# Four chained cross-attention layers on eight cores: the first loads cut into quarters on two DMA queues, and the last tile normalised behind the last products

## The chip, the cores and the metric

The kernel runs on the 8 cores of one Trainium2 chip, one batch element to a core. Nothing is exchanged between the cores. The metric is the device time in microseconds (us) of the slowest core. The time before is 200.83 us, the median of 3 runs (199.97 to 202.79).

## What is computed

Four cross-attention layers follow each other. Each takes the state `x` (112 queries x 320 channels per core, 20 heads of 16) and a context of 375 tokens x 512 channels, which all layers share. Cut to what matters, a layer is:

```
q = heads(x @ Wq)                          # 112 x 320
k, v = heads(text @ Wk), heads(text @ Wv)  # text and image tokens, own weights for each segment
out = softmax(q @ k.T / 4) @ v             # one softmax per segment, results added
small = softmax(q @ k_small.T / 4 + extra) @ v_small   # a few further tokens, layers 0, 1 and 3
x = (out + small) @ Wo + b + x
```

In layers 0 and 2 the first 77 tokens are one softmax segment and the rest another; in layers 1 and 3 there is one. In layer 1 `extra` is a mask made from four boxes. In layer 3 `extra` is the cosine between the attention-weighted text and the few further tokens; the norm it needs comes from products of the probabilities with a Gram matrix of the context.

## The kernel before

All work of a core is written as one list of steps per engine: TensorE (PE), VectorE (DVE), ScalarE (ACT), GpSimd (POOL) and SyncE (SP, which issues nearly all loads). A planner, the class `Plan` and `make_plan` (L224 to L566), makes the lists while the program is built. Each step has an engine, a duration, the steps it comes after and, for loads, a time on one shared DMA line. `order` walks through time: among the steps that can begin within `SLACK` of the earliest one it takes the step with the longest way to the end, to which the table `AHEAD` adds a number for each kind and layer. The result, `ORDER`, only fixes the order on each engine; at run time every engine executes its list strictly in order and waits on semaphores. A step whose input is late holds up everything behind it on its engine.

The start is this. SP issues the first half of the context (`CTX[0]`, two of four chunks of 128 channels) and of the key weight `L0_kip`, then `x`, the constants and the query weight `WQ`, then the other halves, then further weights (`load_first`, L794; the planner's `first`, L306 to L310). DVE clears the accumulators and signals `zeroed`. PE makes the keys of layer 0: `piece_part` plans, `piece` (L869) executes three key tiles; before, each had two parts over the main tokens (one for each half) and a third over the 77 text tokens with the weight `L0_k`. All first parts come before all second parts. The query products `Q` (`queries`, L956) need `x` and `WQ`. Value pieces (`VT`, `V`) follow.

ACT and POOL build selection matrices from the constants. POOL's fixed queue behind that (from L1676 on) is: the key selection, the load of the segments, the value pads, the loads of `bias`, `boxes` and `spatial`. PE then selects heads of queries and keys (`qs`, `ks`); DVE and ACT copy the selected keys to `k_packed` (`kcp`), and the score products `s` read those. DVE also makes the box mask for layer 1 (`mask`, `box_mask` at L1454); the planner knows only that it comes after the last key tile of layer 0, not that it waits for `boxes`. In later layers the keys are packed by DMA from SP (`kp`).

At the end of layer 3, PE multiplies halved probabilities with the Gram matrix (`g`), DVE multiplies the result with the probabilities (`z`, L1610), PE sums these (`N`, L1182), and with the heads `H` (L1200) DVE forms the norms (`n1`), which a chain over ACT and DVE turns into the small softmax (`P`, `pc`) and the last projection (`ys`). Beside that, `pv` sums the values, ACT copies them (`oc`), DVE normalises each tile (`nm`, L1496) and PE projects it (`y`). For layers under 3 POOL finishes some tiles.

Of the kernel before, what the change touches and what calls it, by code (L numbers as in the profile page):

```python
# [116 lines left out]
def ip_parts(p):  # L117

    kind, l, i = p
    if kind == "K" and l == 0:  # L120
        return 2
    return 4 if kind in ("K", "V", "VT", "X", "G") else 1
# [63 lines left out]
SAME, CROSS, LANDING = 0.05, 0.29, 1.71  # L186
SLACK = 0.132
ACT_US, DVE_US, POOL_US, PE_US = 0.16, 0.06, 0.26, 0.03
# [19 lines left out]
def us_pool(columns):  # L208
# [3 lines left out]
AHEAD = {  # L212
# [8 lines left out]
}  # L221
# [71 lines left out]
def make_plan():  # L293
# [10 lines left out]
    mb = 655360 / 270e3  # L304
    half = 711680 / 270e3
    add("SP", "first", 0, 0, 1.6, [], half, "load")  # L306
    add("SP", "x", 0, 0, 0.5, [], 0.6, "load")
    add("SP", "const", 0, 0, 0.5, [], 0.5, "load")
    add("SP", "WQ", 0, 0, 0.5, [], 1.9, "load")
    add("SP", "first", 0, 1, 0.9, [], half, "load")  # L310
    add("SP", "W", 0, "L0_k", 1.1, [], 655360 / 270e3, "load")
# [29 lines left out]
    def piece_part(p, part):  # L341
# [6 lines left out]
        if nth > 2 and PIECES[nth - 2][0] == "G":  # L348
            free.append(("gl",) + PIECES[nth - 2][1:])
        loads = [("W", SMALL_LAYER.get(name[:2], int(name[1])), name)  # L350
                 for name in piece_weights(p) if name != "L0_kip"]
        context = ("ctx", 1, 0) if l else ("first", 0, min(part, 1) if kind == "K" else 1)
        each = NCK // ip_parts(p)
# [31 lines left out]
    def piece_done(p):  # L385
# [3 lines left out]
        if kind == "K":  # L389
# [5 lines left out]
            if i and l:  # L395
                for r in range(3):
                    add("SP", "kp", l, 3 * i + r, 1.3, [made[KPARTS[r]], past("kcp", l - 1, PAIRS - 1),
                                                            past("b", l - 2, CHUNKS - 1)], 0.5, "kp")
        elif kind == "V" or kind == "VT":
# [22 lines left out]
    def front(l):  # L422
        if l:
            add("SP", "WQ", l, 0, 0.7, [("Q", l - 1, 0)], 0.6 * mb, "WQ")
            names = [n for n, _ in LOADS if n.startswith(f"L{l}")] + SMALL_W[l]
            for name in names:
                load_weight(name)
            if l == 3:
                add("SP", "WU", l, 0, 0.7, [("wl", SPLIT.index("L3_k"), 0)], 0.6 * mb, "WU")
            add("SP", "WO", l, 0, 4.0, [("y", l - 1, LAST)], 0.75 * mb, "WO")  # L430
        if l == 3:
            add("POOL", "sqi", 3, 0, 0.3, [("ctx", 1, 0)])
        if l == 0:
            tiles = [("K", 0, i) for i in range(NT)]
            for part in range(3):
                for p in tiles:
                    piece_part(p, part)
            for p in tiles:
                piece_done(p)
        for p in layer_pieces(l):  # L440
            if p[0] == "K" and l == 0:
                continue
            if p == ("V", 0, 0):
                load_weight("S0_v")
                load_weight("S1_v")
                add("SP", "WO", 0, 0, 4.0, [], 0.75 * mb, "load")
            piece(p)

    def back(l):
# [23 lines left out]
        for g in range(GROUPS):  # L473
# [17 lines left out]
            if g == TILES[n][-1]:  # L491
# [7 lines left out]
                else:  # L499
                    us = 2.1 if pooled else 2.4 if both else 1.5  # L500
                add("DVE", "nm", l, n, us, [("oc", l, n), past("nq", l, n - 2), ("nq", l, n - 1) if TWO[l] and n == LAST else None])
                if pooled:
                    add("POOL", "nq", l, n, 4 * us_pool(SQ) + 0.2 if TWO[l] else us_pool(SQ), [("nm", l, n)])
            if l == 3:
# [17 lines left out]
                else:  # L522
                    for i in range(NT):
                        k = NT * g + i
                        add("DVE", "z", l, k, us_dve(448), [("g", l, NT * g + 2), ("p2", l, k), ("N", l, g - 2)])
                        add("PE", "N", l, g + i, 0.45, [("z", l, k), ("pv", l, LAST)])
        last_mx = ("mx", l, H - 1)
# [41 lines left out]
def build(nc, ins, out_t):  # L569
    with ExitStack() as ctx:  # L570
# [89 lines left out]
        wou_in = [sem(f"wou_in{l}") for l in range(LAYERS)]  # L660
        ctx_in = [sem(f"ctx_in{k}") for k in range(2)]
        ctx_half_in, kip_half_in = sem("ctx_half_in"), sem("kip_half_in")
        x_in, const_in, seg_in, bias_in, boxes_in, spatial_in = [sem(n + "_in") for n in
# [116 lines left out]
        def _(sp):  # L780
# [9 lines left out]
            def load_context():  # L790
                for ks in (slice(0, 2), slice(2, 4)):
                    sp.dma_start(CTX[1][:, ks, :], ins["ctx1"][:, ks, :]).then_inc(ctx_in[1], 16)

            def load_first(half):  # L794
                ks = slice(2 * half, 2 * half + 2)
                sp.dma_start(CTX[0][:, ks, :], ins["ctx0"][:, ks, :]).then_inc((ctx_in[0], ctx_half_in)[half], 16)
                sp.dma_start(W[:, SLOT["L0_kip"], ks, :], ins["L0_kip"][:, ks, :]).then_inc((w_in["L0_kip"], kip_half_in)[half], 16)

# [63 lines left out]
        def _(pe):  # L862
            mm = nc.tensor.matmul

            def weight(name):
                pe.wait_ge(w_in[name], 16 if name == "L0_kip" else 32)
                return W[:, SLOT[name], :, :]

            def piece(nth, part):  # L869
# [5 lines left out]
                if part == 0:  # L875
                    if split_piece(p):
                        pe.wait_ge(c_low, 1)
                        pe.wait_ge(c_pad, 1)
                    else:
                        pe.wait_ge(ctx_in[1 if l else 0], 32 if l else 16)  # L880
                    if nth > 2:
# [8 lines left out]
                each = NCK // ip_parts(p)  # L890
                if l == 0 and part * each == 2:
                    pe.wait_ge(ctx_half_in, 16)
                    pe.wait_ge(kip_half_in, 16)
                chunks = range(each * part, each * part + each)
# [357 lines left out]
        def _(act):  # L1252
            def copy(dst, src, scale=1.0):
                return nc.scalar.activation(dst, src, ACT.Copy, scale=scale)  # L1254


            act.wait_ge(zeroed, 1)
# [103 lines left out]
            for kind, l, n in ORDER["ACT"]:  # L1361
# [6 lines left out]
                elif kind == "ch":  # L1368
                    act.wait_ge(ctx_in[1], 32)
                    copy(CTS[:, 0, :, 0:T], CTX[1][:, :, :]).then_inc(c_high, 1)  # L1370
# [303 lines left out]
        def _(pool):  # L1674
# [93 lines left out]
            for kind, l, n in ORDER["POOL"]:  # L1768
# [22 lines left out]
                elif kind == "sqi":  # L1791
                    pool.wait_ge(ctx_in[1], 32)
                    ip = CTX[1][:, :, T - 4:T]
                    g_.tensor_tensor(SQI[:, :, :], ip, ip, ALU.mult).then_inc(sqi_ready, 1)
# [88 lines left out]
```

## Time and profile before

| what | before |
|---|---|
| median of 3 runs | 200.83 us |
| the profiled execution, its time | 200.46 us |
| its span, first to last instruction, slowest core | 198.5 us (core 3) |
| spans of all cores | 192.6 to 198.5 us |
| PE busy on the slowest core | 182.5 us |

The span is what one execution shows from its first to its last instruction on a core; the time has some 2 us around it. Engine shares are averages over stages with different limits, so the stages are read one by one, in order of time. PE's busy time counts pipelined matmuls whose ends are modelled. The granted clock is in parts of full speed, 1.00 being 2.4 GHz and 0.50 being 1.2 GHz.

### The profile page before, as it was taken

The page shows a single profiled execution, that of the slowest core. Times are in us where ns is not written, and L with a number is a line of the kernel's source. Part 1 is how long each engine was busy: PE and PEld are TensorE (multiplying, and loading weights), DVE is VectorE, ACT ScalarE, POOL GpSimd, SP SyncE. Part 2 cuts the span into 40 slices and gives each one's busy share as a digit, 9 for nine tenths or more (in the row PEclk, how much of TensorE's full clock was granted, in tenths as well). Part 3 has the DMA queues.
Part 4 walks back from the last instruction along what each step waited for, and adds up shares of the span by engine and source line. Part 5 has one row for each costly group of instructions (what it writes and reads, how often), then busy time and mean ns, then how long its engine had stood idle before and what let it go on. Part 6 is the DMA issues. An engine that isn't in the chain of part 4 may idle for free.

```text
span 198.5 us, 4546 instructions; the slowest of 8 cores (192.6 to 198.5 us)
## 1 busy us (share of the span) xinstructions
PE 182.5 (92%) x1637; PEld 158.2 (80%) x1637; DVE 115.2 (58%) x324; ACT 110.1 (55%) x270; POOL 73.3 (37%) x119
## 2 busy tenths in 40 slices
PE   0699979997999999979999999999999999999993
PEld 0488758676989975768889999999899689788882
DVE  6201368768457226647662488664528975499851
ACT  2406537678751066578733598855148998671040
POOL 8993007018762001476101515033000589980000
PEclk9999999999699999988999999999999999999965
DMA  6999899359823936970292450670040000000001
GB/s 169 235 305 298 224 262 355 117 144 292 270 87 92 221 89 140 250 290 3 70 162 63 109 193 0 132 143 23 5 94 3 0 0 3 3 3 0 0 0 29
DMA packets 12337, 24.23 MB, mean 122 GB/s; under 512 B 2480, under 2 KB 4892, under 8 KB 12316
## 3 DMA queue, kind: packets, MB, share of 16 engines
q1 hardware_dynamic: 12156, 23.93, 43.2%
q0 software_dynamic: 160, 0.02, 1.0%
q8 instruction: 13, 0.21, 0.5%
q14 instruction: 8, 0.07, 0.1%
HBM read 19.41 MB, written 0.14 MB: 98 GB/s over the span
## 4 chain that ended last, share of the span: by engine, by line
PE 56%; DMA 11%; POOL 8%; SPq 8%; DVE 8%; issue 5%; ACT 2%; DVEq 0%; POOLq 0%
PE pieces L909 15%; PE scores L1021 7%; PE scores_t L1069 6%; PE o_acc L1092 5%; DMA boxes<-in_boxes 5%; DMA weights<-in_L_v 4%; POOL weights L699 3%; DMA constants<-in_constants 3%; SPq L827 2%; PE pieces L913 2%; PE misc L965 2%; PE pieces L924 2%; SPq L805 2%; SPq L829 2%; PE o_acc L1086 1%
## 5 line engine op out<-in xcount | busy, mean ns | idle before, releaser
L1493 DVE TENSOR_REDUCE neg_max<-scores 112x1 fp32r<-112x77 f32 (+2 forms) x120 | 44.2, 409 | 22.9 <-PE scores L1021 21.7
L1349 ACT ACTIVATE probs<-scores_t 128x448 f32<-128x448 f32 (+3 forms) x60 | 31.4, 537 | 6.0 <-PE scores_t L1069 5.8
L1021 PE MATMUL scores<-k_packed,q_packed 114*112 114x368 f32 (+2 forms) x80 | 29.6, 385 | 1.3 <-DVE k_packed L1487 1.1
L1772 POOL TENSOR_TENSOR parts<-weights,parts 128x320 fp32r<-128x320 f32 x24 | 20.2, 873 | 23.2 <-ACT parts L1254 23.2
L1069 PE MATMUL scores_t<-q_packed,k_packed 114*128 114x224 f32 (+3 forms) x120 | 23.7, 293 | 1.8 <-ACT probs L1349 1.7
L1069 PEld LDWEIGHTS scores_t<-q_packed,k_packed 114*128 114x128 f32 (+3 forms) x120 | 20.2, 192 | 3.9 <-ACT probs L1349 2.0
L909 PE MATMUL pieces<-parts,ctx_parts 128*128 128x320 f32 (+4 forms) x120 | 21.8, 316 | 0.0
L699 POOL TENSOR_TENSOR weights<-probs,parts 128x448 f32<-128x448 f32 (+1 forms) x12 | 13.5, 1151 | 19.4 <-ACT parts L1254 19.4
L913 PE MATMUL pieces<-ctx,weights 128*128 128x298 f32 (+1 forms) x40 | 14.0, 477 | 6.8 <-DMA weights<-in_L_kip 6.8
L1021 PEld LDWEIGHTS scores<-k_packed,q_packed 114*112 114x112 f32 x80 | 13.7, 175 | 6.7 <-issue 2.1
L909 PEld LDWEIGHTS pieces<-parts,ctx_parts 128*128 128x128 f32 (+4 forms) x120 | 17.8, 181 | 0.2 <-issue 0.2
L909 PE MATMUL pieces<-ctx_parts,parts 128*128 128x368 f32 (+1 forms) x72 | 16.4, 357 | 0.0
L1092 PE MATMUL o_acc<-probs,v 128*32 128x112 f32 (+3 forms) x480 | 15.5, 271 | 0.0
L1254 ACT ACTIVATE q_packed<-scores_t 50x224 fp32r<-50x224 f32 x40 | 13.7, 351 | 3.2 <-PE scores_t L980 2.1
L1151 PE MATMUL pieces<-parts,gram 128*128 128x448 f32 (+3 forms) x42 | 14.7, 378 | 0.4 <-issue 0.4
L1254 ACT ACTIVATE q_packed<-misc 2x224 fp32r<-2x224 f32 x40 | 13.8, 346 | 2.0 <-PE misc L1039 1.3
L913 PEld LDWEIGHTS pieces<-ctx,weights 128*128 128x128 f32 x40 | 7.9, 218 | 8.4 <-issue 6.8
L1092 PEld LDWEIGHTS o_acc<-probs,v 128*32 128x32 f32 (+3 forms) x480 | 12.5, 115 | 1.6 <-issue 1.6
L909 PEld LDWEIGHTS pieces<-ctx_parts,parts 128*128 128x128 f32 x72 | 12.6, 201 | 0.3 <-issue 0.3
L1643 DVE TENSOR_TENSOR q_parts<-misc,q_parts 128x336 fp32r<-128x336 f32 x4 | 2.0, 507 | 17.4 <-ACT q_parts L1254 17.4
L1618 DVE TENSOR_TENSOR weights<-pieces,weights 128x448 f32<-128x448 f32 (+1 forms) x14 | 8.5, 621 | 5.0 <-PE pieces L1151 3.3
L1719 POOL TENSOR_TENSOR small_k_heads<-small_k,constants 128x128 f32<-128x128 f32 (+3 forms) x6 | 1.7, 298 | 25.0 <-ACT small_v L1254 17.1
(194 smaller groups left out, 362.0 us busy)
## 6 DMA issues: line engine op xcount, KB each, us to landing
k_packed<-k_parts SPq DMA_DIRECT2D x18, 188.0 KB, 4.2
weights<-in_L_k SPq DMA_DIRECT2D x8, 320.0 KB, 6.8
weights<-in_L_v SPq DMA_DIRECT2D x8, 320.0 KB, 9.2
weights<-in_S_k SPq DMA_DIRECT2D x8, 320.0 KB, 9.7
weights<-in_S_v SPq DMA_DIRECT2D x8, 320.0 KB, 9.1
wq<-in_L_q SPq DMA_DIRECT2D x4, 480.0 KB, 5.7
ctx<-in_ctx SPq DMA_DIRECT2D x4, 375.0 KB, 11.3
weights<-in_L_kip SPq DMA_DIRECT2D x4, 320.0 KB, 4.4
```

The lines of the kernel that those rows point to most:

```text
L699: e.tensor_tensor(P2[g % 2][0:r, i, :], PT[(GROUPS * 3 + g) % 4][0:r, i, :], PTS[0:r, g % 2, i, :], ALU.subtract).then_inc(p_double[g in D ...
L909: last = mm(out, left, right, start=(k == 0 and n == 0), stop=(k == NCK - 1 and n == 2))
L913: last = mm(dst[:, t0:m], key_channels(w, k, i), ct[:, k, t0:m], start=(k == 0), stop=(k == NCK - 1))
L1021: mm(SB_[0:SQ, h % 2, 0:n], QP[0:XROWS, u, half, :], KP[l % 2][0:XROWS, u, 0:n], start=True, stop=True).then_inc(s_ready, 1)
L1069: last = mm(dst[:, t, :, :], KP[l % 2][0:XROWS, 2 * g + t, 128 * c:128 * c + r], QP[0:XROWS, 2 * g + t, :, :], start=True, stop=True)
L1092: last = mm(OT[32 * j:32 * j + 32, lo:lo + SQ], value_columns(VA[l % 2], c, GH * g + j)[0:r, :], PT[G % 4][0:r, c, j * SQ:(j + 1) * SQ], s ...
L1151: last = mm(dst[0:r, 0:GH * SQ], GM[0:rj, j, 128 * i:128 * i + r], PTS[0:rj, g % 2, j, :], start=start, stop=(stop and j > i))
L1254: return nc.scalar.activation(dst, src, ACT.Copy, scale=scale)
L1349: nc.scalar.activation(PT[G % 4][0:r, c, :], ST[0:r, n % 2, 0:GH * SQ], ACT.Exp, scale=SCALE).then_inc(exp_done, 1)
L1493: last = v.tensor_reduce(MX[:, h // GH, h % 2, h % GH // 2, s:s + 1], SB_[0:SQ, h % 2, t0:t1], AX.X, ALU.max, negate=True)
L1618: v.tensor_tensor(ZT[g % 2][0:r, i, :], gram_bank(k)[0:r, 0:GH * SQ], P2[g % 2][0:r, i, :], ALU.mult).then_inc(z_ready, 1)
L1772: last = g_.tensor_tensor(WS[:, l % 2, 1, k, :], W[:, SLOT[SPLIT[l]], k, :], WS[:, l % 2, 0, k, :], ALU.subtract)
```

## The change

The context and the weight `L0_kip` for layer 0 are loaded in quarters (one chunk of 128 channels each) in place of halves. The weight quarters go on SP's queue, ahead of `x`, the constants and `WQ`; the context quarters are issued by ACT, as the first thing it does. Quarter k of both counts on one semaphore, `first_in[k]`. The key tiles of layer 0 now have four main parts and the text part. In the planner, the steps `z` of the last group of layer 3 are put among those that the last `nm` comes after; the last `N` steps are priced at 0.8 in place of 0.45; the key packing is given a longer DMA time (2.2 and 0.9 in place of 0.5); `SLACK` is 0.088 in place of 0.132; and the table `AHEAD` is replaced as a whole.

```diff
-    if kind == "K" and l == 0:
-        return 2
     return 4 if kind in ("K", "V", "VT", "X", "G") else 1
...
-SLACK = 0.132
+SLACK = 0.088
...
 AHEAD = {
-    ("M", 0): 327, ("M", 2): 2, ("M", 3): 12.5, ("N", 3): 20.5, ("P", 0): 330.5, ("SS", 1): -1, ("SS", 3): 27,
...
+    ("H", 3): 15.5, ("M", 1): 84, ("M", 3): 153, ("N", 3): 15.5, ("SS", 0): 44, ("SS", 3): 224.5, ("b", 0): 40,
...
-    add("SP", "first", 0, 0, 1.6, [], half, "load")
+    quarter = 355840 / 270e3
+    add("SP", "first", 0, 0, 1.2, [], quarter, "load")
+    for k in range(1, 4):
+        add("SP", "first", 0, k, 0.5, [], quarter, "load")
     add("SP", "x", 0, 0, 0.5, [], 0.6, "load")
     add("SP", "const", 0, 0, 0.5, [], 0.5, "load")
     add("SP", "WQ", 0, 0, 0.5, [], 1.9, "load")
-    add("SP", "first", 0, 1, 0.9, [], half, "load")
...
-                                                            past("b", l - 2, CHUNKS - 1)], 0.5, "kp")
+                                                            past("b", l - 2, CHUNKS - 1)], (2.2, 0.9)[i - 1], "kp")
...
-            for part in range(3):
+            for part in range(5):
...
-                        add("PE", "N", l, g + i, 0.45, [("z", l, k), ("pv", l, LAST)])
+                        plan.steps[normal][3].append(("z", l, k))
+                        add("PE", "N", l, g + i, 0.8, [("z", l, k), ("pv", l, LAST)])
...
-            def load_first(half):
-                ks = slice(2 * half, 2 * half + 2)
-                sp.dma_start(CTX[0][:, ks, :], ins["ctx0"][:, ks, :]).then_inc((ctx_in[0], ctx_half_in)[half], 16)
-                sp.dma_start(W[:, SLOT["L0_kip"], ks, :], ins["L0_kip"][:, ks, :]).then_inc((w_in["L0_kip"], kip_half_in)[half], 16)
+            def load_first(k):
+
+                sp.dma_start(W[:, SLOT["L0_kip"], k, :], ins["L0_kip"][:, k, :]).then_inc(first_in[k], 16)
...
-                if l == 0 and part * each == 2:
-                    pe.wait_ge(ctx_half_in, 16)
-                    pe.wait_ge(kip_half_in, 16)
+                if l == 0 and kind == "K" and part < NCK:
+                    pe.wait_ge(first_in[part], 32)
...
+            for k in range(NCK):
+                act.dma_start(CTX[0][:, k, :], ins["ctx0"][:, k, :]).then_inc(first_in[k], 16)
 
             act.wait_ge(zeroed, 1)
```

## Rows read from the trace of the kernel before

Core 3 is the slowest core; its rows come from the one profiled execution.

**Rows 1.** The page of the slowest core: its span and its busy engine (share, instructions).

```profile
span 198.5 us, 4546 instructions; the slowest of 8 cores (192.6 to 198.5 us)
PE 182.5 (92%) x1637; PEld 158.2 (80%) x1637; DVE 115.2 (58%) x324; ACT 110.1 (55%) x270; POOL 73.3 (37%) x119
```

**Rows 2.** Spans and mean granted TensorE clock of the cores.

```profile
core 0: 198.3 us, clock 0.962
...
core 2: 192.6 us, clock 0.980
core 3: 198.5 us, clock 0.961
```

**Rows 3.** Core 3, timeline of the start: start, us, engine, what [idle before <- releaser].

```profile
2.13 0.43 SPq L848 DMA_DIRECT2D constants<-in_constants  x1
2.60 0.43 SPq L842 DMA_DIRECT2D wq<-in_L_q  x1
...
3.54 0.43 SPq L797 DMA_DIRECT2D weights<-in_L_kip  x1
...
5.13 0.20 ACT L1258 ACTIVATE warm<-ones 1x1 f32<-1x1 f32 x1 [3.11 <-DVE o_acc L1442]
...
6.84 4.20 PE L913 MATMUL pieces<-ctx,weights 128*128 128x290 f32 x8 [6.84 <-DMA weights<-in_L_kip]
...
14.61 2.13 PE L913 MATMUL pieces<-ctx,weights 128*128 128x290 f32 x8
```

**Rows 4.** Core 3, DMA issues of the start: KB each, us from issue to landing.

```profile
xt<-in_x_t SPq DMA_DIRECT2D x1, 168.0 KB, 5.7
constants<-in_constants SPq DMA_DIRECT2D x1, 146.5 KB, 5.7
...
wq<-in_L_q SPq DMA_DIRECT2D x1, 480.0 KB, 6.6
...
ctx<-in_ctx SPq DMA_DIRECT2D x1, 375.0 KB, 8.3
...
weights<-in_L_kip SPq DMA_DIRECT2D x1, 320.0 KB, 8.9
```

**Rows 5.** Core 3, timeline around the box mask and the first score product.

```profile
14.99 0.56 POOL L1704 DMA_DIRECT2D boxes<-in_boxes  x1
...
24.52 1.02 DVE L1459 TENSOR_SCALAR inside<-boxes,constants 112x4 f32<-112x4 f32 x4 [1.44 <-DMA boxes<-in_boxes]
...
27.37 0.42 PE L1021 MATMUL scores<-k_packed,q_packed 114*112 114x368 f32 x1 [1.07 <-DVE k_packed L1487]
```

**Rows 6.** Core 2, the same: the issue of boxes, the mask's first step.

```profile
16.04 0.56 POOL L1704 DMA_DIRECT2D boxes<-in_boxes  x1
...
22.64 1.02 DVE L1459 TENSOR_SCALAR inside<-boxes,constants 112x4 f32<-112x4 f32 x4 [0.41 <-DMA boxes<-in_boxes]
```

**Rows 7.** Core 3 by stretch: busy PE, PEld, DVE, ACT, POOL, PEclk, DMA share, GB/s.

```profile
45.00:50.00 5.00, 3.68 (x80) 3.34 (x80) 4.12 (x16) 4.35 (x13) 4.45 (x7) 1.00 1.01 296
50.00:55.00 5.00, 5.00 (x79) 4.66 (x77) 1.84 (x4) 3.49 (x7) 3.77 (x10) 0.66 0.69 243
85.00:90.00 5.00, 4.22 (x42) 4.02 (x46) 2.22 (x7) 3.81 (x10) 3.79 (x6) 0.75 0.61 238
```

**Rows 8.** Core 3, timeline: ScalarE's wait at 84 us.

```profile
84.03 1.27 ACT L1254 ACTIVATE parts<-weights 128x1280 fp32r<-128x1280 f32 x1 [2.08 <-DMA weights<-in_L_v]
```

**Rows 9.** Core 3, timeline of the end.

```profile
184.56 0.37 PE L1154 MATMUL misc<-parts,gram_low 115*115 115x448 f32 x1
...
184.78 0.27 DVE L1513 STREAM_SHUFFLE sums<-o_raw 128x112 f32<-128x112 f32 x1
...
186.16 1.15 DVE L1618 TENSOR_TENSOR weights<-pieces,weights 128x448 f32<-128x448 f32 x2
...
186.24 0.30 PE L1210 MATMUL scores<-constants,o_raw 128*112 128x128 f32 x1
...
186.83 2.52 PE L1195 MATMUL o_acc<-ones,weights 128*112 128x1 f32 x24 [0.29 <-DVE weights L1618]
```

More of the change, by code:

```diff
@@ L304, in make_plan @@
     mb = 655360 / 270e3
-    half = 711680 / 270e3
-    add("SP", "first", 0, 0, 1.6, [], half, "load")
+    quarter = 355840 / 270e3
+    add("SP", "first", 0, 0, 1.2, [], quarter, "load")
+    for k in range(1, 4):
+        add("SP", "first", 0, k, 0.5, [], quarter, "load")
     add("SP", "x", 0, 0, 0.5, [], 0.6, "load")
@@ L351, in piece_part @@
                  for name in piece_weights(p) if name != "L0_kip"]
-        context = ("ctx", 1, 0) if l else ("first", 0, min(part, 1) if kind == "K" else 1)
+        context = ("ctx", 1, 0) if l else ("first", 0, min(part, 3) if kind == "K" else 3)
         each = NCK // ip_parts(p)
@@ L500, in back @@
                     us = 2.1 if pooled else 2.4 if both else 1.5
-                add("DVE", "nm", l, n, us, [("oc", l, n), past("nq", l, n - 2), ("nq", l, n - 1) if TWO[l] and n == LAST else None])
+                normal = add("DVE", "nm", l, n, us, [("oc", l, n), past("nq", l, n - 2), ("nq", l, n - 1) if TWO[l] and n == LAST else None])
                 if pooled:
@@ L660, in build @@
         wou_in = [sem(f"wou_in{l}") for l in range(LAYERS)]
-        ctx_in = [sem(f"ctx_in{k}") for k in range(2)]
-        ctx_half_in, kip_half_in = sem("ctx_half_in"), sem("kip_half_in")
+        first_in, ctx_in = [sem(f"first_in{k}") for k in range(NCK)], sem("ctx_in")
         x_in, const_in, seg_in, bias_in, boxes_in, spatial_in = [sem(n + "_in") for n in
@@ L791, in load_context @@
                 for ks in (slice(0, 2), slice(2, 4)):
-                    sp.dma_start(CTX[1][:, ks, :], ins["ctx1"][:, ks, :]).then_inc(ctx_in[1], 16)
-            def load_first(half):
-                ks = slice(2 * half, 2 * half + 2)
-                sp.dma_start(CTX[0][:, ks, :], ins["ctx0"][:, ks, :]).then_inc((ctx_in[0], ctx_half_in)[half], 16)
-                sp.dma_start(W[:, SLOT["L0_kip"], ks, :], ins["L0_kip"][:, ks, :]).then_inc((w_in["L0_kip"], kip_half_in)[half], 16)
+                    sp.dma_start(CTX[1][:, ks, :], ins["ctx1"][:, ks, :]).then_inc(ctx_in, 16)
+            def load_first(k):
+                sp.dma_start(W[:, SLOT["L0_kip"], k, :], ins["L0_kip"][:, k, :]).then_inc(first_in[k], 16)
             def load_out(l):
@@ L865, in weight @@
             def weight(name):
-                pe.wait_ge(w_in[name], 16 if name == "L0_kip" else 32)
+                if name != "L0_kip":
+                    pe.wait_ge(w_in[name], 32)
                 return W[:, SLOT[name], :, :]
@@ L878, in piece @@
                         pe.wait_ge(c_pad, 1)
-                    else:
-                        pe.wait_ge(ctx_in[1 if l else 0], 32 if l else 16)
+                    elif l:
+                        pe.wait_ge(ctx_in, 32)
                     if nth > 2:
@@ L1368, in _ @@
                 elif kind == "ch":
-                    act.wait_ge(ctx_in[1], 32)
+                    act.wait_ge(ctx_in, 32)
                     copy(CTS[:, 0, :, 0:T], CTX[1][:, :, :]).then_inc(c_high, 1)
@@ L1791, in _ @@
                 elif kind == "sqi":
-                    pool.wait_ge(ctx_in[1], 32)
+                    pool.wait_ge(ctx_in, 32)
                     ip = CTX[1][:, :, T - 4:T]
```

16 rows, old and new, of the table AHEAD are left out of this document.

## The prediction

> **What bounds the kernel now.** I read the page first, then the cores side by side, then the start and the end of the slowest core in order of time, and last its landing times and stretches. The span of the slowest core is 198.5 us and its TensorE (PE) is busy for 92% of it [rows 1]. So time can only come out where PE stands still, where its clock is low, or where its work gets shorter; this change shortens no work. The reader should next see that the cores differ: cores 0 and 3 need 198.3 and 198.5 us at a granted clock of 0.96, core 2 needs 192.6 us at 0.98 [rows 2]. The time is that of the slowest core, so a place where only the slow cores lose counts in full.
>
> Three places of core 3 matter. First, PE starts at 6.84 us, when the first half of the `L0_kip` weight has landed. What else it waits for, the cleared accumulators, is there earlier: ScalarE's warm-up, which waits for the same clearing, starts at 5.13 us [rows 3]. Second, PE runs out of work at 26.30 us and waits 1.07 us for the first `k_packed` copy, because VectorE (DVE) holds the box mask ahead of that copy in its queue and the mask waits for `boxes` to land at 24.52 us [rows 5]. Third, at 84 us ScalarE has waited 2.08 us for a weight, and the granted clock of the next five microseconds is 0.75 [rows 7, 8]. In the last stage DVE normalises the last tile before it takes the last products [rows 9].
>
> **The change part by part.** *Start.* Before, 695 KB (one half of context and of weight) had to land before PE could start; now it is 347.5 KB, a quarter of each. The halves gave 695 KB by 6.84 us, so a quarter lands by then at the latest, and near 4 us if it scales. PE then starts as the accumulators are cleared: 5.15 us, 1.7 earlier. Both ends: no gain if the quarter needed as long as the half, 1.7 if not; I take 1.7. Does PE stay fed? Its first twelve products run at 0.52 us (4.20 us for eight), those of the second half at 0.27 (2.13 for eight) [rows 3]; the granted clock reads 1.00 in both, yet the ratio is that of 1.2 to 2.4 GHz. A quarter is six products, so at the slow rate the second is wanted at 5.15 + 3.1 = 8.3, the third at 11.4. To know when they land I add up bytes against landings of before: constants 2.13 + 5.7 = 7.83 us (1,009.5 KB with all ahead of them), query weight 2.60 + 6.6 = 9.20 (1,489.5 KB), last half of the weight 3.54 + 8.9 = 12.44 (2,184.5 KB) [rows 3, 4]. Two quarters are 695 KB (6.84), three 1,042.5 KB (7.9), four 1,390 KB (8.9). All are there in time; no gap.
>
> *What it moves.* The SP queue issues four quarters of weight, at about 0.45 us each, where it issued two halves of each tensor; the four context quarters go to ScalarE's queue. Seven issues stand ahead of `L0_k` as before, so that load keeps its place. ScalarE's four issues lie in a wait of 3.11 us for the clearing [rows 3] and cost nothing; without that cover they cost 4 x 0.43 = 1.7 us. But `x`, the constants and the query weight now stand behind 1,390 KB, not 695. The constants end at 1,704.5 KB, which on the line from 9.20 to 12.44 us is 9.20 + 215/695 x 3.24 = 10.2 us: 2.4 later. The query weight ends at 2,184.5 KB, 12.4 us; PE wants it behind the 24 products, at about 14.6, so it is hidden.
>
> The constants are not hidden, and here the gain goes. GpSimd waits for them before its selection matrices, and in its queue behind these stand the segments, the value pads, the bias and then the issue of `boxes`: 14.99 - 7.83 = 7.16 us from the constants to that issue [rows 3 to 5]. Then `boxes` needs 9.5 us to land on core 3; on core 2, where the constants came late and the issue stood at 16.04 us, only 6.6, as the mask starts at 22.64 [rows 5, 6]. After: 10.2 + 7.16 = 17.4 for the issue, and 24.0 with 6.6 or 26.9 with 9.5. I take 6.6, as core 2's issue is the nearest. Mask and copy take 27.37 - 24.52 = 2.85 us [rows 5], so the first score product runs at 26.8, against 27.37 before: 0.6 gained out of 1.7 plus the old wait of 1.07. Left alone PE would have been there at 26.30 - 1.7 = 24.6. The bounds are 24.6 (2.7 gained) and 29.7 (2.3 lost). This assumes that the planner still puts the mask ahead of the first copies; it knows nothing of the wait for `boxes`, and DVE has a gap there.
>
> How far the second queue helps decides the 10.2. If the two queues ran beside each other at full rate each, the constants would land about as before, at 7.8, and the first score product would run at 24.6 to 24.7. The one number for a crowded stretch here is the line above, 695 KB in 3.24 us, with everything on one queue [rows 4]. The Trainium skill, DMA: Bandwidth & Descriptors, section Issuing engines are not separate DMA queues, says that a second issuing engine saves only issue time, since all run on the same 16 DMA engines. By that rule the 10.2 stands and the sum stays as it is; without it the sum would be 2.1 us shorter.
>
> *The end.* The last grams end at 184.56 + 0.37 = 184.93 us. DVE takes their first product at 186.16 because it normalises the last tile from 184.78 [rows 9]. Now the products come first, 1.2 us earlier, and the normalised tile (some 1.4 us) comes behind three products of 0.57, at about 188.2. Only the last projection needs it; PE reaches that well after the norms, which end at 189.35, so it is hidden. But PE gains little: behind the grams it still has the heads (to 186.54) and then 24 norm products of 2.52 us from 186.83; it stood still for 0.29 us [rows 9]. The end gains 0.3. If the planner moves the heads ahead of the grams it is at most the 0.8 us they take; the lower bound is nothing.
>
> *The new order.* `AHEAD`, `SLACK`, the landing time of the key packing and the price of a norm all feed the planner, so the order on every engine may change. The PE rows hold no wait for packed keys in later layers, so there is no priced wait to remove there. The bounds come from the third place: core 3 can gain the 2.08 us wait and about 5 x 0.25 = 1.25 us of low clock [rows 7, 8], at most the 5.9 us to core 2 [rows 2]; it can lose as much by a new wait of that kind. I take 0.
>
> Sum: -0.6 - 0.3 = -0.9. The profiled execution took 200.46 us (span 198.5 and 2.0 around it), 0.4 under the median; on it the sum is 199.6, on the median of 200.83 it is 199.9.
>
> **The rivals.** (1) The start gains in full: `boxes` lands before 21.8 us (24.6 - 2.85), which needs the constants by about 8.0, or the planner moves the mask away. Then -2.7 - 0.3: 197.8. For it speaks that the start of the DMA stream is not busy all the time; against it the row of 10.2 and the rule beside it. (2) The wait at 84 us goes in the new order: a further -3.3, 196.6, and as little as 194 by core 2's span. For it speaks that core 2 shows what a run without the loss takes; against it that the weights' prices are as before, so nothing puts that load or its split elsewhere on purpose. (3) Slower: `boxes` needs 9.5 us as on core 3. The first score product then runs at 29.7, +2.3, after PE has stood still for 5.1 us. Before, a stretch with 1.32 us of idle PE was followed by one at a granted clock of 0.66 [rows 7]; that costs 5 x 0.34 = 1.7 more. +4.0 - 0.3: 204.5. It decides once the idle time brings the clock down; the old wait of 1.07 us did not. (4) A new wait elsewhere in the order eats the gain: 201 to 203.
>
> **How the numbers follow.** Chances: forecast 0.40 (198.6 to 201), full start 0.17, the wait at 84 us gone 0.22, slower by `boxes` 0.12, a new wait 0.09. Two per cent, about what a measurement of this kernel can tell from no change, is 4.0 us: faster means under 196.8, slower over 204.8. Of case 2 most, and a little of case 1, lie under 196.8: 0.24. Over 204.8 lie about half of case 3 and the tail of case 4, with an order that is new everywhere: 0.12. The rest, 0.64, is within. The range reaches from 195.4 (part of case 2) to 203.6 (short of most of case 3).
>
> **What would show it.** Right if PE starts near 5.15 us without a gap before the second quarter, the constants land near 10, `boxes` is issued near 17 and DVE waits for it, and the first score product lies near 27. Wrong if the constants land before 8.5 us, if DVE takes the first copies ahead of the mask, or if cores 0 and 3 no longer lose the time around 84 us. At the end the first of the last products should start at 185 and the norms should end only 0.3 earlier against the grams.

## The result, and the profile of the changed kernel

The changed kernel takes 202.05 us (median of 20 runs) against 201.22 for the kernel before on the same chip (20 runs). The ratio is 1.0067, with a 95% interval of 1.0039 to 1.0094: slower by a little, no difference by the 2% of the text above, and the opposite of the small gain that was forecast. The ratios here leave out runs more than 1.5% above the fastest of their kernel, which on the later chips takes out many runs of the kernel before; so medians over all runs are given beside them.

The profiled execution took 200.57 us. Its cores (span, mean granted clock) answer to [rows 2]:

```profile
core 0: 198.3 us, clock 0.962
core 1: 198.8 us, clock 0.958
core 2: 197.7 us, clock 0.963
core 3: 197.0 us, clock 0.970
```

The slowest core takes as long as before (198.8 us, core 1; before 198.5, core 3), but all eight now stand between 196.9 and 198.8; before they lay between 192.6 and 198.5 [rows 1]. The mean core lost 2.8 us. The start of core 1, as in [rows 3, 5] (timeline: start, us, engine, what, [idle before <- releaser]):

```profile
3.08 0.43 SPq L848 DMA_DIRECT2D constants<-in_constants  x1
...
5.20 2.27 PE L913 MATMUL pieces<-ctx,weights 128*128 128x290 f32 x4 [5.20 <-DVE o_acc L1444]
...
11.38 2.70 POOL L776 CAST k_packed<-constants 128x64 fp32r<-128x64 f32 x12 [3.58 <-DMA constants<-in_constants]
...
18.46 0.56 POOL L1706 DMA_DIRECT2D boxes<-in_boxes  x1
...
26.07 1.02 DVE L1461 TENSOR_SCALAR inside<-boxes,constants 112x4 f32<-112x4 f32 x4 [5.58 <-DMA boxes<-in_boxes]
...
28.38 0.55 DVE L1489 TENSOR_TENSOR k_packed<-scores_t,segments 114x376 fp32r<-114x376 f32 x1
...
28.98 0.65 PE L1021 MATMUL scores<-k_packed,q_packed 114*112 114x368 f32 x1 [4.31 <-DVE k_packed L1489]
```

The reader is to see a chain in which each step waits for the one before it: constants at 11.38, `boxes` issued at 18.46, landed at 26.07, first copy at 28.38, and PE, which started 1.6 us earlier than before, standing still for 4.31 us at the end of it. The same core by stretch (busy PE, PEld, DVE, ACT, POOL, PEclk, DMA share, GB/s), as in [rows 7]:

```profile
25.00:30.00 5.00, 1.02 (x3) 1.02 (x4) 2.84 (x13) 0.00 (x0) 0.21 (x1) 0.83 1.03 314
30.00:35.00 5.00, 5.00 (x15) 4.12 (x15) 2.74 (x9) 1.25 (x3) 0.00 (x0) 0.50 0.77 273
35.00:40.00 5.00, 5.00 (x28) 4.22 (x27) 4.14 (x14) 4.38 (x10) 2.63 (x4) 0.99 0.02 5
```

After the wait the granted clock is 0.50, which is 1.2 of 2.4 GHz, up to 35 us: 15 products in that stretch, where the next holds 28.

Measured from the first score product to the first residual of each layer on VectorE, as mean and range over the eight cores of a profiled execution (us; the last column is the first experiment below):

| | before | changed | changed, boxes first |
|---|---|---|---|
| first score product at | 25.70 (24.30 to 27.37) | 28.40 (27.86 to 28.98) | 23.83 (23.03 to 24.56) |
| first layer from there | 37.98 (37.62 to 38.83) | 38.63 (38.41 to 39.65) | 36.93 (36.82 to 37.19) |
| second layer | 37.91 (35.82 to 40.74) | 35.79 (35.71 to 35.96) | 36.33 (35.72 to 39.24) |
| third layer | 37.19 | 37.93 | 37.91 |
| fourth layer | 52.68 (51.79 to 53.79) | 53.53 (53.11 to 53.89) | 53.45 (51.85 to 54.32) |

Slowest core against slowest core (3 before, 1 after): +1.6 to the first score product, +0.8 in the first layer, -3.6 in the second, +0.8 and +0.6 in the third and fourth: +0.2. On the slowest core two large things happened and nearly cancelled. This accounts for the two profiled executions, 200.46 and 200.57 us; the medians lie 0.8 us apart, and which core is slowest, and where it loses, differs from run to run. In the second trace of the changed kernel (202.07 us) the slowest is core 4, with 37.3 us in the second layer and 55.2 in the fourth.

### The profile page after: what moved, and what is told of

Its sections match the earlier page's. It is cut to its first block, busy times and chain, and to the rows that moved or that the text cites. A ratio compares the mean times of both kernels' runs of the same rounds, so it can differ in the third digit from the quotient of the medians.

```text
span 198.8 us, 4536 instructions; the slowest of 8 cores (196.9 to 198.8 us)
## 1 busy us (share of the span) xinstructions
PE 182.6 (92%) x1637; PEld 158.5 (80%) x1637; DVE 115.5 (58%) x324; ACT 110.4 (56%) x270; POOL 73.3 (37%) x119
## 4 chain that ended last, share of the span: by engine, by line
PE 76%; DMA 8%; POOL 7%; DVE 3%; issue 1%; SPq 1%; ACT 1%; DVEq 0%; POOLq 0%
PE pieces L909 18%; PE scores L1021 7%; PE scores_t L1069 7%; PE o_acc L1092 6%; DMA constants<-in_constants 4%; DMA boxes<-in_boxes 4%; PE pieces L1151 4%; PE pieces L913 3%; PE misc L965 3%; PE pieces L924 3%; POOL weights L700 3%; PE pieces L929 3%; PE o_acc L1195 2%; PE scores L1115 2%; PE pieces L1154 2%; PE scores_t L1115 2%
## 5 line engine op out<-in xcount | busy, mean ns | idle before, releaser
L1495 DVE TENSOR_REDUCE neg_max<-scores 112x1 fp32r<-112x77 f32 (+2 forms) x120 | 44.1, 408 | 23.5 <-PE scores L1021 22.9
L1069 PE MATMUL scores_t<-q_packed,k_packed 114*128 114x224 f32 (+3 forms) x120 | 24.2, 296 | 0.6 <-ACT q_packed L1254 0.6
L1069 PEld LDWEIGHTS scores_t<-q_packed,k_packed 114*128 114x128 f32 (+3 forms) x120 | 19.1, 186 | 4.1 <-issue 1.2
L1021 PEld LDWEIGHTS scores<-k_packed,q_packed 114*112 114x112 f32 x80 | 14.2, 183 | 10.0 <-DVE k_packed L1489 4.8
L909 PE MATMUL pieces<-parts,ctx_parts 128*128 128x320 f32 (+4 forms) x120 | 21.6, 315 | 0.0
L913 PE MATMUL pieces<-ctx,weights 128*128 128x298 f32 (+1 forms) x40 | 14.8, 479 | 5.2 <-DVE o_acc L1444 5.2
L909 PE MATMUL pieces<-ctx_parts,parts 128*128 128x368 f32 (+1 forms) x72 | 15.0, 337 | 0.0
L1092 PE MATMUL o_acc<-probs,v 128*32 128x112 f32 (+3 forms) x480 | 14.7, 260 | 0.0
L1092 PEld LDWEIGHTS o_acc<-probs,v 128*32 128x32 f32 (+3 forms) x480 | 11.7, 110 | 1.0 <-issue 0.8
L924 PE MATMUL pieces<-weights,ctx 128*128 128x320 f32 (+2 forms) x32 | 12.1, 473 | 0.0
L909 PEld LDWEIGHTS pieces<-ctx_parts,parts 128*128 128x128 f32 x72 | 11.9, 189 | 0.2 <-issue 0.2
```

The costliest lines, as they stand in the source:

```text
L909: last = mm(out, left, right, start=(k == 0 and n == 0), stop=(k == NCK - 1 and n == 2))
L913: last = mm(dst[:, t0:m], key_channels(w, k, i), ct[:, k, t0:m], start=(k == 0), stop=(k == NCK - 1))
L924: last = mm(dst[0:r, 0:C], ct[:, k, 128 * i:128 * i + r], w[:, k, :], start=(k == 0), stop=(k == NCK - 1))
L1021: mm(SB_[0:SQ, h % 2, 0:n], QP[0:XROWS, u, half, :], KP[l % 2][0:XROWS, u, 0:n], start=True, stop=True).then_inc(s_ready, 1)
L1069: last = mm(dst[:, t, :, :], KP[l % 2][0:XROWS, 2 * g + t, 128 * c:128 * c + r], QP[0:XROWS, 2 * g + t, :, :], start=True, stop=True)
L1092: last = mm(OT[32 * j:32 * j + 32, lo:lo + SQ], value_columns(VA[l % 2], c, GH * g + j)[0:r, :], PT[G % 4][0:r, c, j * SQ:(j + 1) * SQ], s ...
```

## The experiments

The theory: late constants make `boxes` late, the mask holds the first packed copy in VectorE's in-order queue, PE stands still and its clock falls. The rival theories: the crowded load stream itself costs the time; the new order of the work costs it; the end does. Three groups of four kernels ran, each on one chip with the kernel before (medians 199.49, 201.3, 200.34 us):

| kernel | median, us | ratio to before (95%) | first score product, mean | first layer from there, mean |
|---|---|---|---|---|
| boxes first | 196.0 | 0.9925 (0.9869 to 0.9982) | 23.8 | 36.9 |
| constants first | 196.97 | 0.9955 (0.9914 to 0.9997) | 25.4 | 37.0 |
| old loads | 197.15 | 0.9988 (0.9946 to 1.0029) | 26.0 | 36.9 |
| one queue | 203.98 | 1.0314 (1.0197 to 1.043) | 28.0 | 38.6 |
| changed kernel again | 201.41 | 1.0092 (1.0052 to 1.0132) | 28.3 | 38.8 |
| mask late | 202.4 | 1.0136 (1.0046 to 1.0226) | 24.8 | 42.8 |
| old tables | 203.55 | 1.0179 (1.0094 to 1.0265) | 28.4 | 42.4 |
| end undone | 201.76 | 1.0063 (1.0002 to 1.0124) | 28.1 | 38.5 |
| wait filled | 200.16 | 1.0114 (1.006 to 1.0169) | 28.2 | 37.7 |
| old loads, boxes first | 198.19 | 0.999 (0.9942 to 1.0038) | 25.7 | 37.2 |
| before, boxes first | 199.53 | 0.9988 (0.9921 to 1.0056) | 24.7 | 37.9 |
| boxes first again | 195.92 | 0.9889 (0.9835 to 0.9943) | 24.0 | 37.3 |

**Boxes first.** The issue of `boxes` goes to the front of GpSimd's queue; VectorE gets a wait for the constants, which it had through `boxes` until then.

```diff
+            pool.dma_start(BB[:, :, :], ins["boxes"].to_broadcast([SQ, 4, 4])).then_inc(boxes_in, 16)
             g_.memset(SEG[:, :, :], 0.0).then_inc(seg_zeros, 1)
...
-            pool.dma_start(BB[:, :, :], ins["boxes"].to_broadcast([SQ, 4, 4])).then_inc(boxes_in, 16)
...
+                dve.wait_ge(const_in, 16)
                 dve.wait_ge(boxes_in, 16)
```

> The changed kernel with one edit: GpSimd issues the load of boxes as its first instruction, not behind the constants; VectorE's mask waits for the constants as well, since it reads them. The order on every engine stays. Theory A (the late boxes cost the time: the mask holds up the first copy of packed keys, PE stands still and its clock falls): the wait of PE for that copy goes from 4.3 us to under 0.7, the first score product from 28-29 us to 24.5-25.2, the granted clock of 30 to 35 us from 0.50 to 1.00, the end of layer 0 from 66-68 us to 62-63.5, the time from 202 to 197-199 us. Rival B (the new order of layer 0 is slower by itself, whatever the mask does): the first score product comes earlier, but layer 0 still ends at 65.5 us or later and the time is 200.5-202.5.

It ran in 196.0 us, under the 197 to 199 expected, and in 195.92 when timed again. Core 3, timeline:

```profile
1.28 0.71 POOL L1679 DMA_DIRECT2D boxes<-in_boxes  x1 [0.82 <-POOLq L1879]
...
10.54 2.69 POOL L776 CAST k_packed<-constants 128x64 fp32r<-128x64 f32 x12 [1.49 <-DMA constants<-in_constants]
...
18.95 1.01 DVE L1462 TENSOR_SCALAR inside<-boxes,constants 112x4 f32<-112x4 f32 x4
...
23.03 0.42 PE L1021 MATMUL scores<-k_packed,q_packed 114*112 114x368 f32 x1
```

The constants are nearly as late as in the changed kernel, but the mask waits for nothing at 18.95, PE has no idle time ahead of its first score product, and that product is 4.6 us earlier on the mean of the cores. This one edit is worth 1.4 to 2 points of the ratio (0.9925 and 0.9889, against 1.0067 and 1.0092), and makes a version that is faster than both kernels, than the kernel before by about 1%. It also did not spare every core the second layer's wait: core 4 took 39.24 us there.

The Trainium skill, DMA: Bandwidth & Descriptors, section Rules for kernel authors, says to issue a DMA early and to wait on it late. The trace agrees, with those 4.6 us.

**Constants first.** The constants go to the head of SyncE's queue.

```diff
 ORDER = make_plan()
+ORDER["SP"].remove(("const", 0, 0))
+ORDER["SP"].insert(0, ("const", 0, 0))
```

> The changed kernel with the constants as SP's first load, ahead of the quarters; nothing else. Theory A with the constants as the cause of the late boxes: constants by 5 us, GpSimd starts its selection when its clearing ends (7.8 us, as in the kernel before), boxes issued at about 15 and landed at 21.5-24.5, first score product 24.5-27.3, layer 0 ends at 62.5-65.5, time 198-200. The first quarter lands later by some 0.5 us, still before the accumulators are cleared, so PE starts at 5.2. If the boxes are late for another reason (the crowded stretch at 18 to 26 us itself), they land at 25 or later and the time stays at 201-203.

Core 3, timeline:

```profile
7.94 2.68 POOL L778 CAST k_packed<-constants 128x64 fp32r<-128x64 f32 x12
...
14.99 0.56 POOL L1708 DMA_DIRECT2D boxes<-in_boxes  x1
...
22.23 1.02 DVE L1463 TENSOR_SCALAR inside<-boxes,constants 112x4 f32<-112x4 f32 x4 [2.40 <-DMA boxes<-in_boxes]
...
25.09 0.42 PE L1023 MATMUL scores<-k_packed,q_packed 114*112 114x368 f32 x1 [1.08 <-DVE k_packed L1491]
```

The constants landed at 3.6 to 4.3 us, and GpSimd took them at 7.94, when its clearing had ended. The mask started at 21.6 to 22.9 and the first score product at 24.9 to 26.1, at the price of PE's start, which moved to 5.3 to 7.2, where the expectation left it at 5.2. The time, 196.97 us, is under the 198 to 200 expected. Both halves of the chain (late constants, late `boxes`) are thus shown to be links of it.

**Old loads.** Halves on SyncE's queue in the old order, nothing on ScalarE's; the order of the work stays that of the changed kernel.

```diff
+ORDER["SP"].remove(("first", 0, 2))
+ORDER["SP"].insert(ORDER["SP"].index(("WQ", 0, 0)) + 1, ("first", 0, 2))
...
-            for k in range(NCK):
-                act.dma_start(CTX[0][:, k, :], ins["ctx0"][:, k, :]).then_inc(first_in[k], 16)
```

> The changed kernel, its order on PE, ACT, DVE and POOL untouched, with the loads of the kernel before: halves of context and weight on SP alone, the second halves behind the query weight, nothing on ScalarE's queue. Theory A: PE starts at 6.5-6.9 us instead of 5.2, yet the first score product comes at 25-27.4 us instead of 28-29 and layer 0 ends at 63-66 instead of 66-68; the later layers keep what the new order gives (layer 1 in 35.7-36.0 us on every core); time 198-200. Rival B: layer 0 ends at 67 us or later, time 202-204, as the start only gets later.

The first score product lies at 25.4 to 26.6 us, without a fall of the clock, and the time is 197.15. So the order of the work is not what costs: with the old loads it does at least as well as the kernel before.

**One queue.** The quarters of the context go to SyncE's queue too.

```diff
             def load_first(k):
+                sp.dma_start(CTX[0][:, k, :], ins["ctx0"][:, k, :]).then_inc(first_in[k], 16)
...
-            for k in range(NCK):
-                act.dma_start(CTX[0][:, k, :], ins["ctx0"][:, k, :]).then_inc(first_in[k], 16)
```

> The changed kernel with the context quarters issued by SP, each just ahead of the weight quarter, and nothing on ScalarE's queue. By the rule that both queues run on the same DMA engines nothing is lost but issue time, 4 x 0.45 = 1.8 us for what SP issues behind the quarters: PE starts at 5.2-5.5 us, constants land within 1 us of the 11.3-11.8 with two queues, time 201-203. If two queues in turn delay the constants (they landed 1.2 us later than the line over bytes gave), the constants land near 10.2 us, the first score product comes 1 us or more earlier and the time is 200-201.

PE starts at 5.20 and the constants land at 10.6 to 12.0 us, as with two queues (10.7 to 12.5 in the changed kernel timed again). That is what the rule of the Trainium skill says that the prediction named (DMA: Bandwidth & Descriptors, Issuing engines are not separate DMA queues), and this trace agrees with it at the start. The time does not follow: 203.98 us over four runs (201.81 to 214.66), on a chip on which the changed kernel itself was not run. In the one profiled execution the mean first layer is as long as in the changed kernel; its cores spread more (36.8 to 39.8 us). Why the time is higher is open.

**The changed kernel again**, beside the next three.

> The changed kernel as it stands, timed beside the next three and the kernel before on the chip of this call. The theory (late constants make late boxes, the mask holds the first packed copy in VectorE's queue, TensorE stands still and its clock falls) expects what its trace showed: constants at 11.3 to 11.9 us, boxes at 25 to 26, first score product at 27.9 to 29.0, first layer of 38.4 us or more from that product on, span of the slowest core near 199. A ratio to the kernel before between 1.00 and 1.02.

Constants at 10.7 to 12.5, mask at 24.7 to 26.9, first score product at 27.6 to 29.7, first layer 38.4 to 39.9: as in the first trace.

**Mask late.** The mask goes behind the last packed copy of the first layer on VectorE.

```diff
+ORDER["DVE"].remove(("mask", 1, 0))
+ORDER["DVE"].insert(ORDER["DVE"].index(("kcp", 0, 8)) + 1, ("mask", 1, 0))
```

> The changed kernel, with the box mask behind the last of VectorE's packed copies of the first layer instead of ahead of the first; loads, constants and boxes stay as late as they are. If the in-order wait of the mask is the cause, the first score product runs at 24 to 24.7 us though the boxes still land at 25 to 26, TensorE does not stand still, the first layer takes 36.8 us from that product on, and the time is 3 to 6 us under the changed kernel's (ratio 0.98 to 0.995). If the cause is the crowded load stream itself, or something that the earlier issue of boxes moved by the way, the first score product stays later than 26 us and the time stays within 1 us of the changed kernel's.

The place was right and the time wrong. Core 1, timeline:

```profile
24.74 0.42 PE L1023 MATMUL scores<-k_packed,q_packed 114*112 114x368 f32 x1
...
32.13 2.27 DVE L1463 TENSOR_SCALAR inside<-boxes,constants 112x4 f32<-112x4 f32 x4
...
35.92 2.35 DVE L1497 TENSOR_REDUCE neg_max<-scores 112x1 fp32r<-112x77 f32 x8 [0.33 <-DVE box_mask L1468]
...
36.67 0.39 PE L1023 MATMUL scores<-k_packed,q_packed 114*112 114x368 f32 x1 [3.12 <-DVE neg_max L1497]
```

The first score product is 3.6 us earlier though nothing lands earlier, so the wait at 24 us was the mask's place in the queue. The time was expected 3 to 6 us under the changed kernel's and is 1 us over it: 12 us later the mask stands between PE's scores and their maxima, PE waits 3.12 us there, and the first layer takes 42.8 us. The mask has to run in a gap of VectorE, and it can only if `boxes` is there in time.

**Old tables.** The new loads, with the planner's tables and prices, and the end's order, of the kernel before.

```diff
-SLACK = 0.088
+SLACK = 0.132
...
-                        add("PE", "N", l, g + i, 0.8, [("z", l, k), ("pv", l, LAST)])
+                        add("PE", "N", l, g + i, 0.45, [("z", l, k), ("pv", l, LAST)])
```

> The new loads alone: the planner's tables, prices and the order of the last tile are those of the kernel before. If the order is what took the wait for a weight out of the second layer, some cores take 39 to 41 us for that layer again, while the first still starts its scores at 28 to 29 us with the clock down behind them: 203 to 206 us, ratio 1.01 to 1.03. If the loads took it out (everything comes later and meets other transfers), the second layer takes 36 to 38 us on all cores and the time is within 1 us of the changed kernel's.

Neither expectation was met. The second layer takes 35.7 to 36.0 us on all cores, so the new loads with this plan have no such loss there either; but the plan that these tables give with the new loads has a first layer of 42.2 to 42.7 us. It is a third order, not that of the kernel before, and does not undo the order alone.

**End undone.** The last tile's normalising and its value products go back to where they stood.

```diff
+ORDER["PE"].remove(("pv", 3, 2))
+ORDER["PE"].insert(ORDER["PE"].index(("g", 3, 12)), ("pv", 3, 2))
+ORDER["DVE"].remove(("nm", 3, 2))
+ORDER["DVE"].insert(ORDER["DVE"].index(("z", 3, 12)), ("nm", 3, 2))
```

> The changed kernel with the last tile's normalising back ahead of the last three products on VectorE, and the last small value products back ahead of the last grams on TensorE. If the end is worth the 0.3 us of the forecast, the norms end 0.3 us later against the last residual and the time rises by 0.3, which this cannot resolve; if it is worth more than 1 us, ratio and trace show it; if it gave nothing, the end of the span lies at the same distance from the last residual as in the changed kernel, within 0.2 us.

201.76 us against 201.41: the end gave nothing that can be measured. Waits of PE behind 176 us, first on core 3 with the end undone (columns: waiting line <- releaser: us in total, times, longest):

```profile
PE misc L1148 <- DVE small_probs L1612: 1.4, 1, 1.4
PE o_acc L1096 <- ACT o_raw L1258: 1.2, 1, 1.2
PE pieces L1141 <- ACT small_probs_t L1258: 0.3, 1, 0.3
```

then on core 3 of the changed kernel again:

```profile
PE o_acc L1195 <- DVE weights L1620: 0.5, 1, 0.5
PE pieces L1137 <- ACT small_probs_t L1254: 0.3, 1, 0.3
```

With the end undone the last grams end only 3.65 us before the norms on five of eight cores, where the changed kernel needs 5.0 to 6.4; but four of these, as core 3 here, then wait 1.4 us for the small probabilities, a chain of VectorE and ScalarE behind the norms. Part of the longer distance is only that the changed kernel runs 24 value products in it.

**Wait filled.** Twelve products that nobody reads run on PE ahead of the first score product.

```diff
+                if l == 0 and h == 0:
+                    for _ in range(12):
+                        mm(SB_[0:XROWS, 1, 0:TE], SELK8[:, 0, 0, :], KC[:, 0, 0, :], start=True, stop=True)
                 if l == 0:
                     pe.wait_ge(k_copied[u % 2], u // 2 + 1)
```

> The changed kernel, with 12 products of 128 x 114 x 376 issued on TensorE ahead of the first score product, into the score bank that is not yet in use; nothing reads them. They fill some 3.1 us (0.26 us each, from the four key selections of 1.09 us) of the 3 to 5.3 us in which TensorE stood still. The first score product stays at 27.7 to 29.5 us, since the mask still holds the packed copy. If the idle time brings the clock down, the granted clock behind that product is now 1.00 and the first layer takes 36.8 us from it on instead of 38.4 to 39.9: 1.6 us or more less, ratio 0.995 to 1.00 against the kernel before. If the clock falls for another reason (the work that follows), the layer stays at 38.4 or more and the time stays within 0.5 us of the changed kernel's.

They took 2.47 us, not 3.1, so 1.25 to 3.17 us of the wait were left. The first score product stayed at 27.6 to 28.7 us. By stretch, on core 6, where 2.07 us were left:

```profile
25.00:30.00 5.00, 2.93 (x17) 2.35 (x15) 4.14 (x18) 0.87 (x3) 0.21 (x1) 1.00 1.04 330
30.00:35.00 5.00, 5.00 (x28) 4.35 (x27) 4.36 (x15) 3.84 (x8) 1.65 (x2) 1.00 0.60 215
```

and on core 0, with 3.14 us:

```profile
25.00:30.00 5.00, 1.86 (x9) 1.34 (x7) 3.41 (x14) 0.00 (x0) 0.22 (x1) 0.91 1.04 342
30.00:35.00 5.00, 5.00 (x22) 4.18 (x20) 3.19 (x11) 2.62 (x6) 0.00 (x0) 0.75 0.54 205
```

The four cores with 1.25 to 2.07 us left kept the clock and took 36.9 us for the first layer (36.96 the longest); the four with 2.32 to 3.17 left fell to 0.66 behind the score product and took 38.4 to 38.7. So this fall of the clock comes from the idle time, and it costs 1.5 us or more. The time gained nothing by the ratio, as the slowest core is still one that falls; the changed kernel was not run on this chip, so a small gain is not excluded.

**Old loads, boxes first**, and **before, boxes first**: the edit of the first experiment on the third, and on the kernel before.

> The changed kernel's order with the old loads (halves, all on one queue) and the issue of boxes first. Against the new loads with boxes first (below) it shows what the quarters on two queues are worth once the mask holds nothing. If the earlier start is kept, TensorE starts at 5.7 to 6.8 us here, the first score product runs at 25.4 to 26.2 against 23.0 to 24.6, and the time is 1.5 to 2 us over that kernel's. If the earlier start is lost again behind it, the two times are within 0.5 us.

> The kernel before with the issue of boxes moved to the front of GpSimd's queue, and nothing else. By its trace three of eight cores waited for the mask, 0.53 to 1.07 us, and without a fall of the clock: it gains 0 to 1 us, ratio 0.995 to 1.00. If the mask cost the kernel before more than its waits show, ratio under 0.99: then the earlier boxes, not the loads, would make most of the gain of the version below.

198.19 us against 195.92 with the new loads: the quarters on two queues are worth 2.3 us once the mask holds nothing, and the ratio says the same (0.999 against 0.9889). First score products at 25.2 to 27.2 against 23.2 to 24.8 show where. On the kernel before the earlier `boxes` gains nothing that can be measured (0.9988), though no core waits for the mask any more: seven of eight cores wait for the second layer's weight, 0.98 to 1.81 us, as seven did before (0.90 to 2.26). By the ratios the gain is the loads' own, and late `boxes` is what they lost it to. By the medians a part could be the new order's (198.19 us for the new order with the old loads, 199.53 for the order before, both with `boxes` first); that is open.

**Boxes first again**, beside these.

> The changed kernel with the issue of boxes first, timed again beside the three above on one chip. As before: first score product at 23.0 to 24.6 us, no idle TensorE ahead of it, first layer 36.8 us from there, ratio 0.985 to 0.995, the fastest of the four.

195.92 us, the fastest of the four, with first score products at 23.2 to 24.8 us and no idle PE ahead of them. The first layer takes 36.8 to 37.1 us on six cores and 38.6 and 38.1 on cores 0 and 1, where the clock stays at 1.00; core 0 waits 1.51 us there for a copy by ScalarE.

## Why the prediction was wrong

The time, 202.05 us, lies in the range and within 2% of no change, as the text thought likeliest. It lies outside the forecast's own 198.6 to 201, and the sign was wrong. That it falls into the 201 to 203 of the fourth rival is a coincidence, as that rival's cause, a new wait elsewhere, is not the main one found. Step by step:

- *PE starts at 5.15 and stays fed*: right. 5.20 on all cores, and the 24 products run on from there without a wait on a load.
- *Constants at 10.2*: mis-sized. 11.3 to 11.9 us in the first trace; the line over bytes was 1.2 us short.
- *7.16 us from the constants to the issue of `boxes`*: right, 18.46 - 11.38 = 7.08.
- *6.6 us for `boxes`*: a little short. 26.07 - 18.46 = 7.6 on the slowest core, 6.3 to 7.2 on the others; core 2 of [rows 6] was a fair row, and the 9.5 of [rows 5] came on no core.
- *Mask and copy 2.85 us*: right, 28.98 - 26.07 = 2.91. Together the first score product came at 27.9 to 29.0, not 26.8, inside the bounds of 24.6 to 29.7. "Left alone PE would have been there at 24.6" was good too: 23.0 to 24.6 with boxes first.
- *The step that failed: the start, -0.6.* The two landings together put the first score product of the slowest core 2.2 us behind the forecast, so the term was +1.6 (28.98 against 27.37). And the forecast let PE wait 26.8 - 24.6 = 2.2 us and put no price on the clock. Only the third rival had one, with 1.7 us and a chance of 0.12 for the whole case. The measured wait of 3.0 to 5.1 us brought the clock down on all eight cores and cost 1.6 to 2.9 us (38.4 to 39.7 against the 36.8 of cores that kept it). That is the third rival's mechanism, with a wait near its 5.1 us on the worst core. Its price was right and its chance far too small: the 1.07 us of [rows 5] was evidence for a short wait only. The clock price is shown by the filled wait and by `boxes` first, which takes both the wait and the fall away.
- *The new order: 0*: a second term that missed, in both directions. The loss at 84 us of [rows 8] is gone from this trace: no core waits for that weight, all take 35.7 to 36.0 us for the second layer, and the slowest core got back 3.6 us, which is the second rival's 3.3. The first layer is about 0.8 us shorter where the clock holds (36.8 against 37.6). The third and fourth are 0.7 and 0.85 longer. The third layer's is no loss of the clock: PE shows no idle time in it before or after, and runs 10 products of one kind (`pieces<-parts,ctx_parts`, 128x320) where it ran 7, three that stood in the second layer (core 2 before, core 3 after). The rivals were written as alternatives; the second and the third came together, and their sum is near nothing on the slowest core.
- *The end: 0.3*: not found. VectorE takes the first of the last products 0.24 us behind the last gram on core 1, before 1.23 on core 3, nearly the forecast's 1.2 us earlier. But PE has 24 value products behind the last grams now and waits 0.47 us for their copy, so the norms end 5.1 to 6.4 us behind the last gram, before 4.4 to 5.6. The undone end is as fast.

The clock fall of the first layer is not what lengthens the third and fourth: with `boxes` first, where it is gone, they take 37.91 and 53.45 us, as in the changed kernel. In the fourth the granted clock itself is lower, 0.92 on the mean of the cores with and without the fall, before 0.95; why is open. That the wait for the second layer's weight is weaker in the new order is seen in its traces (at most 1.29 us in the changed kernel timed again, 2.00 us once with boxes first); which entry of the tables did it was not tried.

## What to carry to other kernels

A load that everything else is put ahead of is only late by its bytes at first; follow what is issued behind it, here a 7 KB load two steps down the chain, to the in-order queue in which somebody waits for it. Price a TensorE wait with the clock that may follow, not by its length alone; here that added 1.6 to 2.9 us to waits of 3.0 to 5.1. And when two rivals can be true at once, add them before giving chances.

## What was unexpected on the hardware

The load of `boxes`, 7 KB, takes 5.0 to 6.5 us to land when it is issued first of all (7.2 on one core when timed again), and 6.3 to 7.6 us when issued at 18.5 us into a stream of 250 to 340 GB/s: in these runs so small a load pays nearly its whole time whenever it is issued, and what helped was to move the issue. The length of a wait alone does not decide the clock: with one queue, cores with 2.81 and 3.13 us of idle PE kept 1.00 and took 36.8 us, while in the changed kernel 2.99 us on core 7 brought it to 0.66. Far shorter waits went either way too. In the kernel before all eight cores wait 1.3 us near 47 us; behind it the clock falls on cores 3 and 5, which take 38.8 us for the first layer, and on no other. With the old loads and `boxes` first all eight wait 0.60 us there, and it falls on cores 0 and 1 (38.3 us, the others 36.8 to 36.9). Core 0, then core 2, which kept it:

```profile
47.50:50.00 2.50, 2.50 (x10) 2.50 (x10) 1.83 (x5) 1.85 (x6) 2.42 (x9) 0.50 0.98 276
...
47.50:50.00 2.50, 2.50 (x20) 2.26 (x23) 2.16 (x5) 2.42 (x6) 2.50 (x8) 1.00 1.00 306
```

And the last four products of the last projection ran at a granted clock of 0.50 on every core in both kernels, 1.06 us, where they take 0.61 at 1.00 on four cores with the end undone; yet these four waited 1.4 us for the small probabilities behind it.
